# Cross attention on one core: query matmuls placed elsewhere in the stage of products, and the last chunk's sums split from PSUM

**Trace summary.** How to read it: one execution, slowest core, us unless ns; L and a number is a source line. 1 busy time by engine, 2 the same in 40 slices (tenths; PEclk the granted TensorE clock), 3 DMA queues, 4 the chain that set the end, 5 groups by cost and what they waited for, 6 DMA issues and landing times.

```text
span 1518.4 us, 24716 instructions
## 1 busy us (share of the span) xinstructions
PE 1484.4 (98%) x10310; PEld 1237.7 (82%) x10310; DVE 788.9 (52%) x1596; ACT 666.0 (44%) x1391; POOL 2.8 (0%) x12
## 2 busy tenths in 40 slices
PE   7999999999999999999999999999999999999998
PEld 5764799999975489999987449999998745999998
DVE  6785535444478363443448825435345873453533
ACT  2558633233256852333335783324234577332322
POOL 0000000000000000000000000000000000000000
PEclk9999999999999999999999999999999999999999
DMA  6640011120252001140035100213004500021101
GB/s 240 226 158 1 7 58 67 61 106 27 104 194 96 1 21 52 58 158 19 27 139 181 66 1 20 96 49 133 9 35 169 172 37 2 27 90 57 62 18 44
DMA packets 46681, 117.28 MB, mean 77 GB/s; under 512 B 3661, under 2 KB 5317, under 8 KB 45019
## 3 DMA queue, kind: packets, MB, share of 16 engines
q1 hardware_dynamic: 37036, 93.91, 17.7%
q10 hardware_dynamic: 9535, 21.80, 3.7%
HBM read 77.33 MB, written 39.17 MB: 77 GB/s over the span
## 4 chain that ended last, share of the span: by engine, by line
PE 91%; DVE 4%; ACT 2%; issue 1%; DMA 1%; SPq 0%; ACTq 0%
PE ps_w L523 47%; PE ps_s L523 18%; PE ps_t L523 16%; PE ps_t L533 6%; PE ps_w L533 4%; DVE unit_max L1370 2%; ACT work L1170 1%; PE ps_s L533 1%; DMA xc<-in_L_xattn_Wq_dram 1%; ACT ot L1061 0%; DMA xc<-in_x_dram 0%; DVE ca_mat L1386 0%; DVE ot L1482 0%; ACT ot L1153 0%; DVE xt_l L1396 0%
## 5 line engine op out<-in xcount | busy, mean ns | idle before, releaser
L523 PE MATMUL ps_w<-wo_h,ot 128*128 128x320 f32 x1280 | 310.4, 314 | 0.6 <-DVE ot L1482 0.6
L1140 ACT ACTIVATE work<-ps_s,neg_max 128x150 f32<-128x150 f32 x512 | 152.1, 402 | 223.6 <-DVE neg_max L1428 223.6
L523 PEld LDWEIGHTS ps_w<-wo_h,ot 128*128 128x128 f32 x1280 | 220.3, 188 | 0.9 <-DVE ot L1482 0.9
L1370 DVE TENSOR_REDUCE unit_max<-ps_s 128x1 f32<-128x512 f32 x304 | 193.5, 685 | 44.2 <-PE ps_s L523 42.3
L523 PE MATMUL ps_w<-wo_l,ot 128*128 128x320 f32 x640 | 197.5, 309 | 0.0
L523 PEld LDWEIGHTS ps_w<-v_all,work 120*128 120x128 f32 x1280 | 170.3, 190 | 3.0 <-issue 2.5
L523 PE MATMUL ps_w<-v_all,work 120*128 120x162 f32 (+1 forms) x1280 | 171.3, 288 | 0.0
L1424 DVE TENSOR_REDUCE neg_max<-ps_s 128x6 f32<-128x900 f32 x64 | 70.1, 1095 | 165.1 <-PE ps_s L523 165.1
L523 PE MATMUL ps_s<-keys_h,qt_h 128*128 128x300 f32 (+1 forms) x448 | 140.1, 313 | 0.0
L523 PE MATMUL ps_s<-keys_h,qt_l 128*128 128x300 f32 (+1 forms) x448 | 131.5, 294 | 0.0
L523 PE MATMUL ps_s<-keys_l,qt_h 128*128 128x300 f32 (+1 forms) x448 | 131.1, 293 | 0.0
(11 more groups left out here) (175 smaller groups left out, 2432.6 us busy)
## 6 DMA issues: line engine op xcount, KB each, us to landing
xc<-in_x_dram SPq DMA_DIRECT2D x32, 1280.0 KB, 6.7
out_dram<-work ACTq DMA_DIRECT2D x64, 320.0 KB, 2.2
xt_all<-work SPq DMA_DIRECT2D x60, 256.0 KB, 2.5
xt_l<-xt_all SPq DMA_DIRECT2D x12, 1280.0 KB, 5.5
y_all<-in_L_xattn_Wk_dram SPq DMA_DIRECT2D x4, 960.0 KB
y_all<-in_L_xattn_Wv_dram SPq DMA_DIRECT2D x4, 960.0 KB
pick<-pick_all SPq DMA_DIRECT2D x16, 194.0 KB
xc<-in_L_xattn_Wq_dram SPq DMA_DIRECT2D x1, 1600.0 KB, 10.6
```

The costliest lines, as they stand in the source:

```text
L523: return nc.tensor.matmul(out, lhs, rhs, start=start, stop=stop, skip_group_check=True)
L1140: return nc.scalar.activation(probs[:, h * KEYS:(h + 1) * KEYS], ps_s[:, bank, c * KEYS:(c + 1) * KEYS], exp, bias=neg_max[:, s % 2, h:h + ...
L1370: v.tensor_reduce(unit_max[:, a, n, q:q + 1], bank, AX_X, ALU.max).then_inc(max_free, 1)
```

**Timings so far.**

| | before |
|---|---|
| median of 3 runs | 1520.21 us (1520.14 to 1520.35) |
| the profiled execution, its time | 1520.34 us |
| the profiled execution, its span | 1518.4 us |
| PE (TensorE) busy | 1484.4 us, 98% of the span |
| DVE (VectorE) busy | 788.9 us, 52% |
| ACT (ScalarE) busy | 666.0 us, 44% |
| granted TensorE clock | 1.0 |
| chain that ended last | PE 91%, DVE 4%, ACT 2% |

**Reference program.**

```python
residual = hidden_states                      # x: (4, 2048, 640)
enc, ca = ctx[:, :150, :], ctx[:, 150:, :]    # 150 keys and 4 tokens, 384 wide
query = hidden_states @ Wq
hs = _mha(query, enc @ Wk, enc @ Wv)          # 8 heads of 80
ca_q1 = einsum('btc,th->bch', ca, Wq_ca)[:, indices, :]
ca_hs1 = _mha(ca_q1, residual, residual)
ca_hs2 = _mha(ca_hs1 @ Wq, ca @ Wk_ca, ca @ Wv_ca)
out = (hs + ca_hs2) @ Wout + b_out + residual
```

**Change tried.** The number of query matmuls within the pieces stays 39: three more at piece 6, one fewer at pieces 9, 10 and 12. At pieces 8, 13 and 18, two of them are now issued ahead of the first three units of a chunk instead of behind the products (`Q0_FIRST`). `q0_lows` stands ahead of the last three units of a chunk on VectorE instead of behind them, and `q0_lows(2)` behind the first three units after the last split. For the last chunk VectorE splits from `ps_w` without waiting for ScalarE's copy; ScalarE copies the banks after the split. One unit of maxima is taken behind that split. Behind the last piece, six query matmuls instead of nine stand ahead of `turn_g`, and four instead of three behind it.

```diff
--- before.py
+++ after.py
@@ -156,10 +156,12 @@
            13: (AFTER_TURNED, AFTER_QUERIES), 14: (AFTER_PRODUCTS,), 15: (AFTER_TURNED,), 16: (AFTER_TURNED,), 17: (AFTER_TURNED,),
            18: (AFTER_TURNED, AFTER_QUERIES), 19: (AFTER_PRODUCTS,), 20: (AFTER_TURNED,)}
 UNITS_BEFORE_SPLIT = 12
+UNITS_AFTER_LAST_SPLIT = 1
 Y_SHARED = (0,)
-Q0_FILL = [0] * 6 + [3, 0, 4, 3, 2, 1, 2, 4, 4, 2, 2, 3, 4, 4, 1]
+Q0_FILL = [0] * 6 + [6, 0, 4, 2, 1, 1, 1, 4, 4, 2, 2, 3, 4, 4, 1]
+Q0_FIRST = {8: 2, 13: 2, 18: 2}
 Q0_ENDS = (6, 12, 17)
-Q0_SPLIT, Q0_TURNED, Q0_TRIPLE = 9, 3, 5
+Q0_SPLIT, Q0_TURNED, Q0_TRIPLE = 6, 4, 5
 UNREAD = 4
 UNREAD_SUMS, UNREAD_SETUP = 3, 4
 ALL_RUNS = range(7)
@@ -724,8 +726,8 @@
                             max_units(first, M_BANKS)
                             first += M_BANKS
 
-                    if m in Q0_ENDS:
-                        queries0(done, Q0_FILL[m])
+                    ahead = Q0_FILL[m] if m in Q0_ENDS else Q0_FIRST.get(m, 0)
+                    queries0(done, ahead)
                     triple(AFTER_TURNED)
                     if m >= 1:
                         i, kt = divmod(m - 1, KT)
@@ -733,8 +735,7 @@
                         if i and kt == 1:
                             turn_g(i - 1)
                     triple(AFTER_PRODUCTS)
-                    if m not in Q0_ENDS:
-                        queries0(done, Q0_FILL[m])
+                    queries0(done + ahead, Q0_FILL[m] - ahead)
                     done += Q0_FILL[m]
                     triple(AFTER_QUERIES)
                 queries0(done, Q0_SPLIT)
@@ -1048,10 +1049,10 @@
                 copy_x(0)
                 take_values(VT_HALF - 1)
 
-                def copy_y(i):
+                def copy_y(i, banks=(0, 1)):
 
                     act.wait_ge(gx_used, b * GX + (i + 1) * KT)
-                    for bank in range(1 if i in Y_SHARED else 2):
+                    for bank in banks:
                         st = i * ST + 2 * bank
                         nc.scalar.activation(y_all[:, st:st + 2, :, 0:GYW], gy(bank), copy).then_inc(y_copied[bank], 1)
 
@@ -1094,7 +1095,7 @@
                         q0_highs(i - 2)
                     move_maxima(m, AFTER_TURNED)
                     if i and kt == 0:
-                        copy_y(i - 1)
+                        copy_y(i - 1, (0,) if i - 1 in Y_SHARED else (0, 1))
                     if b == 0 and m == KT + 2:
                         act.wait_ge(vw2_out, 16 * 3)
                     if i and kt == 2:
@@ -1102,11 +1103,13 @@
                     move_maxima(m, AFTER_PRODUCTS)
                     move_maxima(m, AFTER_QUERIES)
                 move_maxima(GX, AFTER_TURNED)
-                copy_y(CHUNKS - 1)
+                act.wait_ge(g_split, CHUNKS * (b + 1))
+                copy_y(CHUNKS - 1, (0,))
+                copy_g(CHUNKS - 1)
                 q0_highs(2)
-                copy_g(CHUNKS - 1)
+                copy_y(CHUNKS - 1, (1,))
                 for t in range(triples, MOVED):
-                    if t == MOVED - 2:
+                    if t == MOVED - 1:
                         q0_highs(3)
                     move_maximum(t)
                 q0_highs(4)
@@ -1347,15 +1350,20 @@
                     if i in Y_SHARED:
                         dve.wait_ge(gx_used, b * GX + (i + 1) * KT)
                         v.tensor_copy(y_all[:, i * ST + 2:(i + 1) * ST, :, 0:GYW], gy(1)).then_inc(y_copied[1], 1)
-                    for bank in range(2):
-                        dve.wait_ge(y_copied[bank], b * CHUNKS + i + 1)
                     if i:
                         dve.wait_ge(gt_full, b * CHUNKS + i)
-                    st = i * ST
-                    raw = y_all[:, st:st + ST, :, YW:GYW]
-                    v.tensor_copy(gst[:, :, :, TOK:2 * TOK].bitcast(F32R), raw)
-                    splits.done(v.tensor_copy(gst[:, :, :, 0:TOK].bitcast(F32R), raw))
-                    v.tensor_tensor(gst[:, :, :, 2 * TOK:3 * TOK].bitcast(F32R), raw, gst[:, :, :, 0:TOK],
+                    if i < CHUNKS - 1:
+                        for bank in range(2):
+                            dve.wait_ge(y_copied[bank], b * CHUNKS + i + 1)
+                        st = i * ST
+                        raw = y_all[:, st:st + ST, :, YW:GYW].rearrange("p (a t) h k -> p a (t h) k", a=2)
+                    else:
+                        dve.wait_ge(gx_used, b * GX + (i + 1) * KT)
+                        raw = ps_w[:, 0:2, 0:2 * HEADS * GYW].rearrange("p a (q k) -> p a q k", k=GYW)[:, :, :, YW:GYW]
+                    parts = gst[:, :, :, :].rearrange("p (a t) h k -> p a (t h) k", a=2)
+                    v.tensor_copy(parts[:, :, :, TOK:2 * TOK].bitcast(F32R), raw)
+                    splits.done(v.tensor_copy(parts[:, :, :, 0:TOK].bitcast(F32R), raw))
+                    v.tensor_tensor(parts[:, :, :, 2 * TOK:3 * TOK].bitcast(F32R), raw, parts[:, :, :, 0:TOK],
                                     ALU.subtract).then_inc(g_split, 1)
 
                 def unit_maxima(first, n):
@@ -1398,15 +1406,19 @@
                 first = 0
                 for i in range(1, CHUNKS):
                     chunk = per_chunk + (UNITS_EARLY if i < CHUNKS - 1 else 0)
-                    unit_maxima(first, UNITS_BEFORE_SPLIT)
+                    behind = 0 if i < CHUNKS - 1 else UNITS_AFTER_LAST_SPLIT
+                    unit_maxima(first, UNITS_BEFORE_SPLIT - behind)
                     split_g(i)
+                    unit_maxima(first + UNITS_BEFORE_SPLIT - behind, behind)
                     if i < CHUNKS - 1:
-                        unit_maxima(first + UNITS_BEFORE_SPLIT, chunk - UNITS_BEFORE_SPLIT)
+                        unit_maxima(first + UNITS_BEFORE_SPLIT, chunk - UNITS_BEFORE_SPLIT - M_BANKS)
                         q0_lows(i - 1)
+                        unit_maxima(first + chunk - M_BANKS, M_BANKS)
                     first += chunk
                 splits.close()
+                unit_maxima(first, M_BANKS)
                 q0_lows(2)
-                unit_maxima(first, per_chunk)
+                unit_maxima(first + M_BANKS, per_chunk - M_BANKS)
                 place_maxima(0)
                 q0_lows(3)
                 take_ca(0)
```

**Effect.** Run time stayed within half a per cent, down by 0.37%.

The changed kernel took 1514.85 us (median of seven runs, 1514.15 to 1515.81) against 1520.39 us before (seven runs, 1520.14 to 1520.93): a ratio of 0.9963, 95% interval 0.9953 to 0.9973, 5.5 us less. The profiled execution took 1514.80 us, with a span of 1512.9 us.

The account below looks back on a forecast made before the run. TensorE was taken to bound the kernel: 1.6 us a batch of covered waits, less 0.2 for VectorE, nothing from the last chunk's split, gives 1.4 us a batch, 5.6 over four, 1520.2 to 1514.6 us; range 1511.3 to 1517.9.

Parts of the forecast that it names:

- no matmul is added: Stage of products: TensorE bounds the kernel and gets no extra matmuls, only moved queries; its holes total 1.6 us a batch.
- the three waits on the turned columns: First three units of a chunk: two queries ahead cover each 0.34 us hole, 1.0 us a batch over three.
- the wait at piece 6: Second chunk's products wait for VectorE's copy to y_all: three more queries (0.7 us) cover the 0.6 us hole.
- 0.2 us off for VectorE: Where moved queries are missing behind, VectorE's maxima hold back some of the 1.6 us: 0.2 us a batch deducted.
- the sum: Whole kernel: 1.4 us a batch saved, 5.6 us over four batches, from 1520.2 to 1514.6 us.
- the split straight from the banks: Last chunk: first units start about 0.6 us earlier, but VectorE's maxima limit, with q0_lows(2) between them; nothing gained.
- The strongest way to no gain: Chunks of 18 units: VectorE limits and returns most holes as bank waits, leaving 0.5 us a batch, 1518.2 us.

Follow-up runs that it names:

- the queries' part alone: The changed kernel with the last split, its query counts (9 and 3), ScalarE's order and the place of q0_lows(2) as before the change: 1514.27 us, ratio 0.9960.
- the split's part alone: The changed kernel with query counts within the pieces as before, no queries ahead of chunks' first units, q0_lows behind chunks' last units: 1520.68 us, ratio 1.0002.

**Why the prediction was right, and where its terms were off.**

The main cause: in the stage of products of each batch TensorE stood still in four places. At the first triple of units of a chunk (three chunks) it waited for ScalarE's copy of the turned columns, and at piece 6, ahead of the second chunk's products, for VectorE's copy to y_all. The change puts query matmuls into these waits that were to be done anyway. The changed kernel took 1514.85 us against 1520.39; with the queries' part alone it took 1514.27 us, and with the split's part alone 1520.68 us.

(Each batch is taken in four chunks of five pieces, counted through to 20. A unit is one matmul of 512 columns whose maximum VectorE takes, and three of them are a triple. With turn_ca TensorE turns what VectorE has made of the maxima. The split is VectorE's, of the last chunk's columns; q0_highs on ScalarE and q0_lows on VectorE take out the queries' banks.)

- The forecast said that TensorE bounds this stage and that no matmul is added. That held: 10310 matmuls in both, and both kinds of wait are gone from the trace after.
- It took 0.34 us for each of the three waits on the turned columns, 1.0 us a batch. This term was too small. With the two queries ahead of each of these triples put back behind the products, the kernel took 1519.39 us, 4.5 us more over four batches; in its trace each batch is 1.3 us longer up to the last products (and its first batch starts 0.45 us earlier, which takes a part of that off). At piece 18 the first triple started 0.94 us after the turned piece before (1196.67 to 1197.61 us) and 1.00 us after (1191.52 to 1192.52), with two queries in between, so they cost 0.06 us there; the next triple then follows 0.47 us sooner. That is 0.41 us for a wait that reads 0.34 in brackets.
- It took 0.6 us (0.57 in the trace) for the wait at piece 6. This term was too large. With the old counts of queries by piece the kernel took 1515.93 us, 1.1 us more, 0.3 us a batch. The three queries more do fill the wait to the full (from the third query to the products it was 0.97 us; now three more queries and the products fit in 0.98 us). But of the three queries (0.7 us) missing at pieces 9, 10 and 12, TensorE waits out a part at VectorE: the triple behind piece 10 takes 0.83 us, and 0.60 with the old counts.
- It took 0.2 us off for VectorE, whose maxima would hold the gain back where the queries are missing. Such a loss came, but of about 0.3 us: 0.2 at the place just named and 0.1 at piece 13, where the first triple takes 0.61 us instead of 0.50. Another 0.1 us is lost at the start of the stage of sums, which the forecast did not see.
- So the nearness of the sum is in part luck. The waits were worth about 1.8 us a batch (three of 0.41 and one of 0.57), not 1.6; about 0.3 us was held back by VectorE and 0.1 us lost behind it, not 0.2 together: 1.4 us a batch forecast, 1.46 to 1.48 measured in the traces. And the first batch started 0.36 us later in the profiled execution after: 1514.6 us forecast, 1514.85 measured.
- It said that the split straight from the banks starts the units behind it 0.6 us earlier and that VectorE takes this back, as q0_lows(2), 0.69 us long, now stands between two triples' maxima instead of in its idle time. That held: the first triple starts 0.6 us earlier, and at the fourth this is gone, as the third triple waits 0.6 us for a bank. From the first maximum behind the last split on, VectorE's rows show no idle time, neither before nor after; from there to turn_ca it was 8.10 us before (1209.43 to 1217.53 us) and is 8.64 us after (1203.29 to 1211.93), and q0_lows(2) takes up 0.59 us of that. With the split's part alone nothing was won. That VectorE sets this end, and not TensorE, was shown by leaving out half of the reading of the last 12 maxima: 1510.52 us, turn_ca 0.95 us earlier in each batch, with TensorE's work unchanged. No run left q0_lows(2) at its old place beside the new split.
- Not forecast: the split's part costs 0.1 us a batch. Its counts leave one query behind turn_ca, so that the last q0_highs and q0_lows come late and the first maxima of the sums wait. From the first scores to the first sums it took 3.4 us in the kernel before and with the queries' part alone, and 3.5 us in the changed kernel and with the split's part alone. With that query put ahead of turn_ca it took 3.4 us again, and the kernel 1514.35 us. The difference of this time to the changed kernel's is no larger than the spread of its runs; it is the traces that carry this point.
- The strongest way to no gain, that VectorE would hold back nearly all of it in the chunks of 18 units (1518.2 us), came only in the part told above: 1.54 us of the 1.8 arrived at the last products.
- The place of q0_lows on VectorE was moved together with the queries in every run that gained, so what that move gives or costs by itself is not shown.

**What to carry to other kernels.**

Work that has to be done anyway and depends on nothing near is worth most in the waits of the engine that bounds. Price a wait from start to start (what fits in without moving what follows), and then look at the place from which the filler was taken: if another engine sets the pace there, part of the gain stays behind. Before bringing a result forward, look for the last engine ahead of the next stage; here VectorE had no idle time from its first maximum behind the last split on, and the 0.6 us by which that maximum came earlier went to work that had lain in its idle time before.

**What the runs showed of the hardware.**

- The idle figure in brackets on a PE row understates a wait here: 0.34 us shown, 0.41 us recovered at piece 18 by the start times, and 0.42 to 0.45 us for each wait (1.27 to 1.36 us for three) between the kernels with and without the two queries. The Trainium skill, page "Perfetto Trace Analysis", section "Tensor Engine Instruction (MATMUL, LD_WEIGHTS)", says that TensorE's end times are estimated from the size of the instruction and a delay of SBUF, and not observed. This trace agrees: four turning matmuls read 0.60 us, but the query behind them starts 0.36 us after them (1191.52 to 1191.88 us). A wait within a merged row of matmuls has no bracket at all: the third triple behind the last split is 1.09 us long instead of 0.54, and only the row of its weight loads shows the wait, 0.41 us.
- The two copies of 128 columns on VectorE took 227 and 219 ns from SBUF and 280 ns each from PSUM; the subtraction behind them took 293 ns with an operand in SBUF and 291 ns with it in PSUM. The Trainium skill, page "VectorE: DVE Perf Modes", section "The perf-mode tier table (the rule you actually need)", gives a copy of fp32 from SBUF two elements a cycle, and a two-input operation one wherever its operands lie; the section "Why PSUM operands drop a tier" says that fp32 from PSUM gets one. The durations agree with that order, though not with a factor of two between the copies. Splitting from the banks thus costs VectorE about 0.1 us in two copies, and saves the wait for ScalarE's copy of 0.98 us: the split starts 1.22 us after the last products instead of 2.20 us.
